# Decoder layer: feed-forward angles in turns, feed-forward ahead of the decays, wider convolution shares and softmax halves on Pool

**Trace summary.** The page is one execution under the profiler, slowest core; times in us unless marked ns, Lnnn a source line. Parts: engine busy times, 40 slices in busy tenths (PEclk is TensorE's granted clock), DMA queues, the critical chain, the costliest instruction groups (busy, mean ns, idle before and its releaser), DMA issues.

```text
span 5053.2 us, 169112 instructions
## 1 busy us (share of the span) xinstructions
PE 4291.3 (85%) x67680; PEld 3651.9 (72%) x67680; DVE 3466.0 (69%) x9700; ACT 2740.0 (54%) x7381; POOL 2063.7 (41%) x2135
## 2 busy tenths in 40 slices
PE   7988979888798887988879888798887988879796
PEld 5876758677686776867768677686776867768685
DVE  5776667767577675776756867567675776756775
ACT  4655646556365554655546555465554655546463
POOL 4524335253352533525334253342533526244261
PEclk8988979888798887988879888798887988979888
DMA  3010110101102011010110101101011020110100
GB/s 111 12 62 24 38 56 12 65 21 45 48 12 69 16 46 48 14 67 16 46 48 14 67 16 46 48 14 67 16 46 48 14 77 6 52 42 22 63 4 20
DMA packets 42313, 197.12 MB, mean 39 GB/s; under 512 B 5744, under 2 KB 20352, under 8 KB 20864
## 3 DMA queue, kind: packets, MB, share of 16 engines
q1 hardware_dynamic: 37120, 181.31, 10.6%
q10 hardware_dynamic: 4352, 4.20, 0.2%
HBM read 181.29 MB, written 4.19 MB: 37 GB/s over the span
## 4 chain that ended last, share of the span: by engine, by line
PE 62%; issue 19%; DVE 8%; ACT 6%; POOL 5%; DMA 1%; SPq 0%; POOLq 0%; DVEq 0%; ACTq 0%
PE bank L819 11%; PE bank L901 6%; PE bank L994 5%; PE bank L1002 5%; PE bank L1041 4%; PE bank L935 4%; PE bank L1023 3%; PE bank L853 2%; PE bank L1033 2%; PE bank L1014 2%; PE bank L1166 2%; PE bank L883 2%; DVE co L1339 2%; PE bank L974 2%; PE bank L977 1%
## 5 line engine op out<-in xcount | busy, mean ns | idle before, releaser
L819 PE MATMUL bank<-xT,w_part 128*128 128x256 f32 x4096 | 1020.0, 411 | 54.6 <-DVE co L1339 52.4
L819 PEld LDWEIGHTS bank<-xT,w_part 128*128 128x128 f32 x4096 | 841.6, 208 | 204.7 <-DVE co L1339 67.0
L1339 DVE SCALAR_TENSOR_TENSOR co<-bank,conv_w,co 128x253 f32<-128x253 f32 (+2 forms) x2016 | 796.1, 469 | 43.5 <-ACT co L495 43.5
L495 ACT ACTIVATE co<-bank,conv_w 128x256 f32<-128x256 f32 x896 | 365.2, 482 | 480.6 <-PE bank L819 480.1
L316 POOL TENSOR_TENSOR x_both<-x_both 128x512 f32<-128x512 f32 x112 | 141.9, 1267 | 845.2 <-ACT x_both L507 845.2
L935 PE MATMUL bank<-desk 32*32 32x64 f16 (+1 forms) x15360 | 279.0, 192 | 160.0 <-POOL desk L345 57.1
L563 ACT ACTIVATE desk<-bank 96x256 f16<-96x256 f32 x512 | 192.9, 377 | 385.1 <-PE bank L935 383.0
L935 PEld LDWEIGHTS bank<-desk 32*32 32x32 f16 x15360 | 202.3, 96 | 239.0 <-issue 209.3
L901 PE MATMUL bank<-space 128*96 128x128 f32 x1536 | 277.3, 339 | 114.0 <-issue 72.4
L1427 DVE STREAM_TRANSPOSE desk<-desk 96x256 f16<-96x256 f16 x512 | 223.4, 436 | 184.0 <-ACT desk L563 177.3
L422 POOL TENSOR_TENSOR rs_y<-lnr,minus_half 128x2 f32<-128x2 f32 x48 | 33.6, 699 | 733.3 <-DVE lnr L1555 733.3
(11 more groups left out here) (247 smaller groups left out, 10575.7 us busy)
## 6 DMA issues: line engine op xcount, KB each, us to landing
w_part<-in_w_parts SPq DMA_DIRECT2D x160, 1024.0 KB, 4.9
x_both<-in_x SPq DMA_DIRECT2D x16, 256.0 KB, 2.8
x_tok<-in_x SPq DMA_DIRECT2D x16, 256.0 KB, 2.7
out_x<-x ACTq DMA_DIRECT2D x16, 256.0 KB, 2.5
ctx_sb<-in_ctx SPq DMA_DIRECT2D x16, 77.0 KB
w_o<-in_w_o SPq DMA_DIRECT2D x1, 1024.0 KB, 4.9
xwq<-in_xwq SPq DMA_DIRECT2D x1, 512.0 KB, 5.8
xwk<-in_xwk SPq DMA_DIRECT2D x1, 512.0 KB, 6.1
```

Of the source, the lines that this page charges most:

```text
L495: ins = A(co[:, i, :], src[:, j, :], ACT.Copy, scale=conv_w[:, i, CONV - 1:CONV])
L819: ins = MM(bank[4 + q][:, T * j:T * j + T], w_part[e][:, k, o:o + DH], xT[:, k, :], start=(k == 0), stop=(k == KC - 1))
L1339: v.scalar_tensor_tensor(o, src[:, j, 0:T - late_by], conv_w[:, tile, k:k + 1], o, ALU.mult, ALU.add).then_inc(s["tap_v"], 1)
```

**Timings so far.**

- median of 3 runs: 5045.81 us (5034.06 to 5066.8)
- profiled execution: 5054.99 us, span 5053.2 us
- busy share of the span: PE 85%, DVE 69%, ACT 54%, POOL 41%
- first stretch between chunk stages: about 265 to 407 us
- busy in 310 to 340 us: PE 22.67, DVE 27.73, ACT 10.27, POOL 5.88 us
- busy in 374 to 400 us: PE 19.28, DVE 16.74, ACT 10.43, POOL 0.00 us

**Reference program.**

```python
# 1. gated delta rule with 8 heads of 128 and 3 key/value pairs per token
q, k, v = (silu(causal_conv4(x @ W, w)) for W, w in ...)   # 1 + 3 + 3 parts of 8 x 128 columns
beta = 2 * sigmoid(x @ Wb);  g = -exp(A_log) * softplus(x @ Wa + dt_bias)
for t in tokens:
    S = S * exp(g_t)
    for i in range(3):
        S = S + beta_ti * outer(k_ti, v_ti - k_ti @ S)
    o_t = q_t @ S
x = norm(x + (rmsnorm(o) * silu(x @ Wg)) @ Wo)
# 2. cross-attention to 77 context rows, 16 heads; a temperature per head
scores = Q @ K.T / sqrt(16)
t_head = exp(clip(mlp(mean(scores), mean(max(scores)), var(softmax(scores)))))
x = norm(x + softmax(Q @ K.T / (2 * t_head)) @ V @ Wo + bo)
# 3. feed-forward, 1024 wide
hidden = x @ W1 + b1
act = relu(hidden + 0.1 * (cos(th) * w_re + sin(th) * w_im) * w_im * sin(th + 0.1 * hidden))
x = norm(x + act @ W2 + b2)
```

**Patch.** Feed-forward: the phase, the bias and the division by two pi are folded into `theta` once; ACT writes the angle in turns from PSUM beside the hidden value, DVE takes the nearest whole number off in two passes, and ACT's sine multiplies by a full turn. The hidden matmuls come ahead of `decays` of the next batch on PE, the whole feed-forward ahead of it on ACT and up to the layer norm on DVE; the banks are 3, 0, 1, 2 (hidden), 2 and 1 (output), 3 and 0 (decay sums). Convolution: parts 3, 4 and 5 give four heads instead of two to ACT and Pool; the buffer of products is larger and lies in `state_all`. Cross-attention: for the second token tile, Pool does the subtraction of the maximum, the multiplication by the temperature and that by the reciprocal of the sum.

```diff
-POOL_TILES = 2
-TAPS = ADDS * (H - POOL_TILES)
+POOL_TILES = [2, 2, 2, 4, 4, 4, 2]
...
-        tap = lay([(POOL_TILES, T)] * (CONV - 1), at)
+        tap = lay([(H // 2, T)] * (CONV - 1), [state_all, 0])
...
 # Pool
             def part(b, n):
...
+                k = POOL_TILES[n]
+                o, (t0, t1, t2) = co[:, n * H + H - k:n * H + H, :], [u[:, 0:k, :] for u in tap]
+                pool.tensor_tensor(t1, t0, t1, ALU.add).then_inc(s["add_p"], 1)
+                pool.tensor_tensor(o, o, t2, ALU.add).then_inc(s["add_p"], 1)
                 pool.wait_ge(s["add_p"], at + 2)
...
+                pool.tensor_tensor(o, o, t1, ALU.add).then_inc(s["add_p"], 1)
...
+            def tail_scores(b):
+                pool.wait_ge(s["stat_v"], 2 * b + 2)
+                pool.tensor_tensor(qk[:, half(1), :], qk[:, half(1), :], stat[:, 0, half(1)].unsqueeze(2).to_broadcast([P, XH, SK]),
+                                   ALU.subtract).then_inc(s["d_p"], 1)
+
+            def tail_weights(b):
+                pool.wait_ge(s["it_v"], b + 1)
+                pool.tensor_tensor(qk[:, half(1), :], qk[:, half(1), :], inv_t[:].unsqueeze(2).to_broadcast([P, XH, SK]), ALU.mult).then_inc(s["d2_p"], 1)
+                pool.wait_ge(s["rinv_v"], 2 * b + 2)
+                pool.tensor_tensor(ex[:, half(1), :], ex[:, half(1), :], r_1[:, half(1)].unsqueeze(2).to_broadcast([P, XH, SK]), ALU.mult).then_inc(s["exn_p"], 1)
...
             def between(b, more):
...
-                    for n in range(EARLY - 1):
+                    part(b + 1, 0)
+                    part(b + 1, 1)
+                tail_scores(b)
+                if more:
+                    part(b + 1, 2)
+                tail_weights(b)
+                if more:
+                    for n in range(3, EARLY - 1):
                         part(b + 1, n)
...
 # ACT
                     if n > 0 or not first(b):
                         act.wait_ge(s["add_p"], ADDS * ((PARTS - 1) * b + n))
...
+                    for j in range(POOL_TILES[n]):
+                        h = H - POOL_TILES[n] + j
+                        i, src = n * H + h, bank[4 + h // 2][:, T * (h % 2):T * (h % 2) + T]
...
+                            ins = A(tap[k][:, j, late_by:], src[:, 0:T - late_by], ACT.Copy, scale=conv_w[:, i, k:k + 1])
+                        if h % 2 == 1:
+                            ins.then_inc(s["prod_a"], 1)
...
             def tail_ffn(b):
-                for q, bk in enumerate((3, 0, 1, 3)):
+                def evacuate(q):
+
+                    bk = FFN_BANKS[q]
                     act.wait_ge(s["hid_ps"], 4 * b + q + 1)
+                    for j in range(2):
+                        f = 2 * q + j
+                        ins = A(arg[:, f, :], bank[bk][:, T * j:T * j + T], ACT.Identity, bias=theta[:, f:f + 1], scale=0.1 / TWO_PI)
+                    ins.then_inc(s["turn_a"], 1)
...
+                def sine(q):
+
+                    act.wait_ge(s["rnd_v"], 8 * b + 2 * q + 2)
+                    A(rnd[:, 2 * q:2 * q + 2, :], arg[:, 2 * q:2 * q + 2, :], ACT.Sin, scale=-TURN_BELOW).then_inc(s["sin_a"], 1)
+
+                evacuate(0)
+                evacuate(1)
+                sine(0)
+                evacuate(2)
+                sine(1)
+                evacuate(3)
+                sine(2)
+                sine(3)
...
+                tail_ffn(b)
                 decays(b + 1)
-                tail_ffn(b)
                 stage_kq(b + 1, 0)
...
 # PE
                 tail_x2(b)
+                tail_ffn(b, more)
                 decays(b + 1)
-                tail_ffn(b, more)
+                tail_ffn_out(b, more)
                 part(b + 1, EARLY)
...
 # DVE
+                def fraction(q):
+
+                    qs = slice(2 * q, 2 * q + 2)
+                    v.wait_ge(s["turn_a"], 4 * b + q + 1)
+                    v.tensor_scalar(rnd[:, qs, :], arg[:, qs, :], MAGIC, None, ALU.add).then_inc(s["rnd_v"], 1)
+                    v.wait_ge(s["rnd_v"], 8 * b + 2 * q + 1)
+                    v.scalar_tensor_tensor(arg[:, qs, :], rnd[:, qs, :], MAGIC, arg[:, qs, :], ALU.subtract, ALU.subtract).then_inc(s["rnd_v"], 1)
+
+                fraction(0)
+                fraction(1)
                 for q in range(4):
...
+                    activate(q)
+                    if q < 2:
+                        fraction(q + 2)
+                if more:
+                    decays(b + 1)
+                    finish(b + 1)
...
                 part(b + 1, 6)
-                decays(b + 1)
-                finish(b + 1)
-                tail_ffn(b)
+                tail_ffn(b, more)
```

More of the change, by code:

```diff
@@ L21 @@
 ADDS = CONV - 1
-POOL_TILES = 2
-TAPS = ADDS * (H - POOL_TILES)
+POOL_TILES = [2, 2, 2, 4, 4, 4, 2]
+TAPS_AT = [ADDS * (H * n - sum(POOL_TILES[:n])) for n in range(PARTS)]
+PRODS_AT = [sum(POOL_TILES[:n]) // 2 for n in range(PARTS)]
 BLK = 32
@@ L36 @@
 PI_BELOW = 3.1415925
+TURN_BELOW = 6.283185
 LOG_T_MIN, LOG_T_MAX = float(np.log(0.1)), float(np.log(10.0))
@@ L201, in build @@
             ao_ps yln_v bst_v mv_v ve_v rs_l_p x1_v x1b_p x1T_ps x1T_a ctxT_ps ctxT_a kx_ps kx_a vx_ps vx_v
-            qx_ps qx_a sc_ps qk_a stat_v d_v e1_a esq_a s1_v s2_v r1_v var_v h1_ps h1_a h2_ps h2_a h3_ps
-            lt_v it_a it_v d2_v e2_a se_v rinv_v eT_ps eT_v av_ps exn_v aoT_a x2_ps x2_v x2b_p
-            x2T_ps x2T_a hid_ps hid_a arg_v rnd_v sin_a q_v act_v x3_ps x3_v stored""".split()
+            qx_ps qx_a sc_ps qk_a stat_v d_v d_p e1_a esq_a s1_v s2_v r1_v var_v h1_ps h1_a h2_ps h2_a h3_ps
+            lt_v it_a it_v d2_v d2_p e2_a se_v rinv_v eT_ps eT_v av_ps exn_v exn_p aoT_a x2_ps x2_v x2b_p
+            x2T_ps x2T_a hid_ps hid_a turn_a rnd_v sin_a q_v act_v x3_ps x3_v stored""".split()
         s = {n: sem(n) for n in names}
@@ L224, in build @@
         BANKS = H // 2
+        FFN_BANKS = (3, 0, 1, 2)
         EARLY = PARTS - 1
@@ L313, in part @@
                 at = ADDS * ((PARTS - 1) * b + n)
[L314 to L317, removed]
+                pool.wait_ge(s["prod_a"], PRODS_AT[PARTS - 1] * b + PRODS_AT[n + 1])
+                k = POOL_TILES[n]
+                o, (t0, t1, t2) = co[:, n * H + H - k:n * H + H, :], [u[:, 0:k, :] for u in tap]
+                pool.tensor_tensor(t1, t0, t1, ALU.add).then_inc(s["add_p"], 1)
+                pool.tensor_tensor(o, o, t2, ALU.add).then_inc(s["add_p"], 1)
                 pool.wait_ge(s["add_p"], at + 2)
                 pool.tensor_tensor(none[:], ones[:, 0:1], ones[:, 0:1], ALU.subtract)
-                pool.tensor_tensor(o, o, tap[1], ALU.add).then_inc(s["add_p"], 1)
+                pool.tensor_tensor(o, o, t1, ALU.add).then_inc(s["add_p"], 1)
             def chunks(b):
@@ L502, in part @@
                     act.wait_ge(s["pad_v"], b + 1)
-                    for j in range(POOL_TILES):
-                        i = n * H + H - POOL_TILES + j
+                    for j in range(POOL_TILES[n]):
+                        h = H - POOL_TILES[n] + j
+                        i, src = n * H + h, bank[4 + h // 2][:, T * (h % 2):T * (h % 2) + T]
                         for k in range(CONV - 1):
                             late_by = CONV - 1 - k
-                            ins = A(tap[k][:, j, late_by:], src[:, j, 0:T - late_by], ACT.Copy, scale=conv_w[:, i, k:k + 1])
-                    ins.then_inc(s["prod_a"], 1)
+                            ins = A(tap[k][:, j, late_by:], src[:, 0:T - late_by], ACT.Copy, scale=conv_w[:, i, k:k + 1])
+                        if h % 2 == 1:
+                            ins.then_inc(s["prod_a"], 1)
                     if late:
@@ L514, in decays @@
                 act.wait_ge(s["gsum_ps"], b + 1)
-                A(e_in[:].rearrange("p a c -> p (a c)"), bank[0][:, 0:2 * CH * H], ACT.Exp).then_inc(s["gsum_a"], 1)
-                A(e_out[:], bank[0][0:L, 2 * CH * H:3 * CH * H], ACT.Exp).then_inc(s["gsum_a"], 1)
+                A(e_in[:].rearrange("p a c -> p (a c)"), bank[3][:, 0:2 * CH * H], ACT.Exp).then_inc(s["gsum_a"], 1)
+                A(e_out[:], bank[3][0:L, 2 * CH * H:3 * CH * H], ACT.Exp).then_inc(s["gsum_a"], 1)
                 for q in range(4):
@@ L683, in tail_scores @@
                 for t in range(TT):
-                    act.wait_ge(s["d_v"], 2 * b + t + 1)
+                    act.wait_ge(s[("d_v", "d_p")[t]], b + 1)
                     A(ex[:, half(t), :], qk[:, half(t), :], ACT.Exp, scale=DK ** -0.5).then_inc(s["e1_a"], 1)
@@ L699, in tail_weights @@
                 for t in range(TT):
-                    act.wait_ge(s["d2_v"], 2 * b + t + 1)
+                    act.wait_ge(s[("d2_v", "d2_p")[t]], b + 1)
                     A(ex[:, half(t), :], qk[:, half(t), :], ACT.Exp).then_inc(s["e2_a"], 1)
@@ L719, in tail_ffn @@
                     ins.then_inc(s["hid_a"], 1)
-                for q in range(4):
-                    act.wait_ge(s["rnd_v"], 16 * b + 4 * q + 4)
```

(74 more changed lines are left out.)

**Estimate beforehand.** No engine was taken as full between chunk stages: PE's fixed order and a chain through ACT, DVE and Pool that ends last. 9 us times 15, less 5 us in the first batch, gives 130 us: 4915 us, range 4845 to 4990.

**Outcome.** New time over old: 0.9922, so faster.

| | before | after |
|---|---|---|
| median | 5050.9 us (10 runs, 5031.62 to 5067.1) | 5008.81 us (10 runs, 5004.48 to 5026.57) |
| ratio | | 0.9922, 95% interval 0.9905 to 0.994 |
| profiled execution | 5054.99 us, span 5053.2 us | 5005.12 us, span 5003.3 us |
| busy share | PE 85%, DVE 69%, ACT 54%, POOL 41% | PE 85%, DVE 64%, ACT 58%, POOL 47% |

The kernel is 0.8% faster, 42 us by the medians. That is above the top of the forecast range (4990 us).

The account below looks back on a forecast made before the run.

Parts of the forecast that it names:

- the feed-forward's gain: Between two batches' chunk stages: earlier hidden matmuls and fewer DVE passes gain 14 us to the output matmuls.
- The first piece: Feed-forward on PE: put ahead of the decays, the hidden matmuls start some 7 us earlier.
- 6 us of saved DVE passes: Feed-forward range reduction on DVE: 1.5 us less per bank pair, four times, 6 us.
- The 2 us that the decay exponentials: Decay exponentials on ACT, moved behind the sines: cost the gate projection about 2 us.
- 5 us a batch and 5 us once: Convolution parts 3 to 5: alternating products and adds delay the attention values' eviction 5 us; first batch's parts lose 5 us.
- way to slower: Pool's wide adds at 3 us or more and TensorE's clock dropping: values 16 us late, 5080 us; slower 0.05.
- The 2.4 us a part: Convolution parts 3 to 5: wider work for ACT and Pool takes 2.4 us each off DVE.
- The softmax halves on Pool: Cross-attention softmax: the halves on Pool come out even, within 1 us.

**Why the prediction was wrong: the direction held, two terms of its sum did not.**

The main cause of the small gain: the wide convolution parts (parts 3 to 5, with four heads on ACT and Pool instead of two) gave back 101 us of the 143 us that the rest of the change won, and they did so through their single product buffer. The kernel took 5008.8 us (5050.9 before). With two heads for ACT and Pool in every part, all else changed, it took 4908.1 us; with the wide parts kept and a second buffer for part 4's products alone, 4910.9 us. The forecast was 94 us too low, and most of that, 75 us, is another term, the feed-forward's gain, which was put at 14 us a batch and came to 9.

Point by point:

- **The feed-forward, fewer DVE passes and its place ahead of the decays, was to gain 14 us a batch to the end of the output matmuls: the move held, the sum did not, and this is the step that failed most.** The feed-forward part alone took 4916.0 us, 135 us less than before, or 9.0 us a batch, where 14 us times 15 would have been 210. The first piece was right: the hidden matmuls start 7.0 us earlier (100.9 us after the transposes of the next batch's input, with which the stretch between two chunk stages begins; 107.9 before). The second was not: 6 us of saved DVE passes were added to it as if DVE set the end (7 and 6 also make 13; where the fourteenth comes from is not said). Before, PE did wait for DVE there, 4.34, 0.55 and 1.83 us among the output matmuls; but with the decays put between hidden and output matmuls PE has work of its own in that time. A gain of 14 us would have left PE 18.5 us from the start of the hidden matmuls to the end of the output matmuls, and PE has more work than that there: 7.2 us of hidden matmuls, 4.7 of decays and 8.9 of output matmuls back to back, busy 20.71 of 20.80 us in the first stretch, while DVE is through 6 us earlier. At the full clock throughout it would still be about 19.0 us, an estimate that gives the 32 output matmuls the 7.17 us of the 32 hidden ones. In 8 of the 15 stretches the hidden matmuls took 8.8 to 10.0 us, at a granted clock of 0.81 in the second, where it was 1.00 in the first. To the end of the output matmuls the gain was therefore 10.9 us (122.5 against 133.4). With 3.5 us of DVE passes put back per batch that kernel took 4910.1 us, 0.976 of the kernel before beside it (0.974 without them), where bound by DVE it would have taken about 4972, or 0.984. What the other 2.5 us of saved passes were worth, no run shows.
- **Between the gain of 10.9 us at the output matmuls and the 9.0 us a batch in the time stand two smaller things.** The profiled executions of the two kernels differ by 149 us, 9.9 a batch, where the medians of the runs differ by 135. And the chunk stage is 0.4 us a batch longer in the mean (0.9 in the median), for which no cause was found.
- **The 2 us that the decay exponentials, moved behind the sines, were to cost the gate projection did not appear.** ACT was through with them in time and waited 3.3 us for the first bank of the gate projection, as it had before. They stand in no sum of the forecast.
- **The wide parts were to cost 5 us a batch and 5 us once, because products and adds alternate in one buffer: the mechanism held, the size was too small.** Products of 4.46 us and adds of 7.3 us do alternate in the one buffer. Part 5's products were forecast to end at 360 us, which is 5.8 us behind the eviction of the attention values at 354.2, and 5 was carried on; the eviction came 6.2 us later than before (94.0 against 87.8 us). What the sum left out is the lower clock behind PE's wait of 4.79 us, which the forecast had named in its way to slower, together with adds of 3 us or more (they took 2.35). The output projection of the attention ran at a mean granted clock of 0.59 there, its matmuls took 634 ns in the median and 379 ns without the wait, and it lasted 6.22 us instead of 3.72. x2T, the transposed input of the feed-forward, was 7.0 us late, which ate the whole 7 us that moving the feed-forward had won. In the first batch's input stage the cost was 9.8 us and not 5 (81.3 us from the transposes to the gate, 71.5 before).
- **The 2.4 us a part that DVE no longer spends on taps were given no price in the sum: no run contradicts that.** The wide parts took 107 us off DVE's busy time (3301.2 us with narrow parts, 3193.8 with wide ones), but with the second buffer the wide parts took 4910.9 us and the narrow ones 4908.1, which is no difference. That is the net of DVE's relief and of the doubled work on ACT and Pool; the relief by itself was not measured.
- **The softmax halves on Pool were to come out even: right.** With them on Pool 4908.1 us, with them on DVE 4916.0, intervals of the ratios 0.9684 to 0.9738 and 0.9713 to 0.9759.

In sum: the forecast had 210 us won and 80 lost; measured were 135 won by the feed-forward, about 8 by the softmax halves, which may be nothing, and 101 lost. That makes 75 us less won by the feed-forward, 21 more lost by the wide parts and 8 more won elsewhere; 5 us are the median of the kernel before, which the forecast took as 5045.8 and which is 5050.9 over all runs. The change fell among the outcomes within 1%, to which 0.12 had been given.

The Trainium skill, on the page "Perfetto Trace Analysis", section "Optimization Strategy", says that the same gap repeating on the engine that should be saturated can mean that there is no room for the next tile, and names the buffer count. This trace agrees: PE's 4.79 us ahead of the attention's projection came back in all 15 stretches, and one more buffer took it away (0.24 us).

**What to carry to other kernels.**

When work is made wider on a helper engine, look at who refills its buffer and what stands behind that in the refiller's fixed order: here ACT's wait for Pool held up an eviction that had nothing to do with the convolution, and the gain of another part of the change went there. Before adding two savings of one stage, ask which engine ends it once the first is made; DVE passes saved behind a PE that is busy without a gap are worth nothing more. A wait of PE is to be priced with the matmuls behind it, which may run slower: here 2.5 us on top of 4.79, read from rows of the same projection at either clock. It is a range and not a fixed price, as the last point below shows.

**What the runs showed of the hardware.**

- Pool's multiplication by the temperature (128x1232) takes 3.50 us in each of the 16 batches, while its subtraction of the maximum and its multiplication by the reciprocal of the sum, of the same shape, take 2.25 us. It starts 0.05 us behind DVE's multiplication of the other half, which has two SBUF inputs and lasts 1.44 us; the timeline of the changed kernel:

```profile
327.56 1.44 DVE L1646 TENSOR_TENSOR desk<-desk,inv_t 128x1232 f32<-128x1232 f32 x1
327.61 3.50 POOL L441 TENSOR_TENSOR desk<-desk,inv_t 128x1232 f32<-128x1232 f32 x1 [5.05 <-DVE inv_t L1644]
```

  The extra 1.25 us are close to DVE's own time. The Trainium skill, on the page "SBUF — State Buffer", section "Who interferes with whom", says that a DVE instruction with two SBUF inputs contends with a GpSimd instruction that reads SBUF; these rows agree. The trace of the kernel before has the same pairing on one Pool add, with and without: of 112 adds of that line, 128x512 each, 97 take about 1.27 us, and 15, one in each stretch, take about 2.56. Those are the ones beside DVE's subtraction of the maximum, which has two SBUF inputs:

```profile
294.92 1.44 DVE L1570 TENSOR_TENSOR desk<-desk,stat 128x1232 f32<-128x1232 f32 x1
294.93 2.56 POOL L320 TENSOR_TENSOR co<-co,x_both 128x512 f32<-128x512 f32 x1
```

- A Pool add of 128x1024 takes 2.35 us and one of 128x512 1.27 us: doubling the width does not quite double the time.
- In the changed kernel, behind 5.0 us in which PE was busy for 0.26, the granted clock of TensorE was 0.59 over the next 6.3 us, the output projection of the attention, and 1.00 in the same projection with the second product buffer, where PE waited 0.24 us. A wait alone does not decide it: behind the same wait of 3.03 us the hidden matmuls of the kernel with the feed-forward alone took 7.17 us in 7 of 15 stretches (granted clock 1.00 in the first) and 8.8 to 10.0 in the others (0.81 in the second), and in the changed kernel 7.17 us in all 15.
